# Identity turns on TensorE during the weight-row load, and an earlier copy of the turned rows in slot 2

### Which function is being tuned?

```python
h = tok_w[x]                                         # 16 sequences x 128 tokens x 128
xn = layernorm(h)
Q, K, V = xn @ Wq.T, xn @ Wk.T, xn @ Wv.T            # 64, 64, 128 wide
dist = max(|Q|^2 + |K|^2 - 2 Q K^T, 0)
h = h + softmax(-dist / (2 lam^2)) @ V
xn = layernorm(h)
leaf = soft_tree(sigmoid(xn @ rw.T + rb))            # 8 leaf weights for each token
y_e = gelu(xn @ w1[e] + b1[e]) @ w2[e] + b2[e]       # 8 experts, 128 -> 512 -> 128
out = h + sum_e leaf[e] * y_e
```

### What does the change do?

TensorE turns the identity 18 times once the identity is there, ahead of its wait for the weight rows; the identity turns ahead of the first normalized rows become 24 instead of 15. In slot 2 ScalarE copies the next group's turned rows between the gelu and the high part, no longer behind the high part.

```diff
@@ scalar @@
                         gelu(*ahead)
                     if s == 1 and g > 0:
                         leaves_turned(g)
+                    if c and s == 2:
+                        turned(c)
                     if ahead[0] < G:
                         high(*ahead)
                     if c:
-                        if s == 2:
-                            turned(c)
                         if s == 3:
@@ tensor @@
             mm, turn = nc.tensor.matmul, nc.tensor.transpose
+            def fill(count):
+                for i in range(count):
+                    turn(hid[1][:, N + i % 4 * P:N + i % 4 * P + P], ident[:, :], ident[:, :])
+
             pe.wait_ge(ident_ready, 1)
+            fill(18)
             pe.wait_ge(rows_in, 16 * 6)
             turn(hid[1][:, 0:P], wkq_rows[:, :], ident[:, :])
@@ tensor @@
-            def fill(count):
-                for i in range(count):
-                    turn(hid[1][:, N + i % 4 * P:N + i % 4 * P + P], ident[:, :], ident[:, :])
-
             first, second = HALVES
-            fill(15)
+            fill(24)
             norm_turn(0, first)
```

### What does the profiler show before the change?

One profiled execution on the slowest core, in us unless ns is written; L12 is line 12 of the kernel. 1 busy time (PEld: TensorE's weight loads), 2 busy tenths in 40 slices (PEclk: granted clock), 3 DMA queues, 4 the chain that ended last, 5 costly groups with the idle time before them and its releaser, 6 DMA issues.

```text
span 225.7 us, 3081 instructions
## 1 busy us (share of the span) xinstructions
PE 214.8 (95%) x1045; PEld 176.7 (78%) x1045; DVE 176.6 (78%) x327; ACT 166.7 (74%) x253; POOL 91.5 (41%) x71
## 2 busy tenths in 40 slices
PE   0998899999999999999999999999999999999995
PEld 0976776888678887888888888888888888888885
DVE  3568689999796798775997798776997775999644
ACT  2078889989587777779687777779687787756840
POOL 4756709969688220203078420203073200222220
PEclk9999999999999999999999999999999999999999
DMA  2299318000001006600001006600000005700001
GB/s 43 62 305 374 100 54 322 0 3 0 0 0 35 15 0 189 232 4 1 0 1 35 15 0 190 232 3 0 0 1 0 3 0 182 241 0 3 0 0 47
DMA packets 11966, 15.18 MB, mean 67 GB/s; under 512 B 1888, under 2 KB 8623, under 8 KB 11951
## 3 DMA queue, kind: packets, MB, share of 16 engines
q1 hardware_dynamic: 10942, 13.80, 18.8%
q0 software_dynamic: 512, 1.05, 1.7%
q10 hardware_dynamic: 496, 0.15, 0.3%
HBM read 13.87 MB, written 1.11 MB: 66 GB/s over the span
## 4 chain that ended last, share of the span: by engine, by line
PE 88%; ACT 3%; DVE 3%; issue 1%; SPq 1%; POOL 1%; DMA 1%; ACTq 0%; POOLq 0%
PE hid L947 12%; PE hid L952 12%; PE hid L948 12%; PE y L987 12%; PE y L988 12%; PE y L992 12%; PE hid L1013 2%; PE pa L896 2%; PE hid L998 2%; PE y L982 2%; PE pa L905 1%; PE pa L887 1%; PE pa L926 1%; PE pa L920 1%; PE pa L880 1%
## 5 line engine op out<-in xcount | busy, mean ns | idle before, releaser
L521 ACT ACTIVATE g_full<-hid,small_t 128x512 f32<-128x512 f32 x120 | 80.3, 688 | 30.6 <-PE hid L952 27.1
L711 DVE TENSOR_TENSOR g_lo<-g_full,g_hi 128x1024 fp32r<-128x1024 f32 x60 | 81.9, 1366 | 15.0 <-ACT g_hi L531 14.2
L406 POOL TENSOR_TENSOR acc<-acc,part 128x512 f32<-128x512 f32 x23 | 33.9, 1475 | 88.3 <-DVE part L721 88.3
L947 PE MATMUL hid<-x_hi,w_hi 128*128 128x512 f32 (+1 forms) x132 | 53.0, 402 | 0.8 <-ACT x_hi L501 0.8
L952 PE MATMUL hid<-x_lo,w_hi 128*128 128x512 f32 (+1 forms) x132 | 50.5, 386 | 0.0
L948 PE MATMUL hid<-x_hi,w_lo 128*128 128x512 f32 (+1 forms) x132 | 50.5, 383 | 0.0
L987 PE MATMUL y<-g_hi,w_hi 128*128 128x512 f32 x120 | 48.5, 404 | 0.0
L988 PE MATMUL y<-g_hi,w_lo 128*128 128x512 f32 x120 | 46.9, 391 | 0.0
L531 ACT ACTIVATE g_hi<-g_full 128x1024 fp32r<-128x1024 f32 x39 | 41.3, 1060 | 1.1
L992 PE MATMUL y<-g_lo,w_hi 128*128 128x512 f32 x120 | 37.2, 391 | 0.0
L399 POOL TENSOR_TENSOR w_lo<-w_raw,w_hi 128x512 fp32r<-128x512 f32 x15 | 26.0, 1750 | 9.5 <-DVE xn L630 7.3
(11 more groups left out here) (121 smaller groups left out, 211.1 us busy)
## 6 DMA issues: line engine op xcount, KB each, us to landing
leaf_bc<-leaf_scratch SPq DMA_DIRECT2D x16, 512.0 KB, 5.4
w_raw<-in_L_ffn_w_dram SPq DMA_DIRECT2D x16, 256.0 KB, 5.9
out_dram<-h SPq DMA_DIRECT2D x3, 256.0 KB, 7.1
h<-in_L_tok_w_dram,ids_cols POOLq DMA_INDIRECT x12, 3.3
out_dram<-h SPq DMA_DIRECT2D x2, 64.0 KB, 1.6
out_dram<-h ACTq DMA_DIRECT2D x2, 64.0 KB, 1.6
wv_rows<-in_L_attn_Wv_dram SPq DMA_DIRECT2D x1, 64.0 KB
h<-in_L_tok_w_dram,ids_first POOLq DMA_INDIRECT x4, 2.5
```

Of the source, the lines that this page charges most:

```text
L406: nc.gpsimd.tensor_tensor(acc[:, :], acc[:, :], part[:, e % 2, :], ALU.add).then_inc(added, 1)
L521: last = nc.scalar.activation(to[:, t * N:(t + 1) * N], hid[u % 2][:, t * N:(t + 1) * N], ACT.Gelu, bias=b1_t(e, kp * UT + t))
L711: dve.tensor_tensor(g_lo[:, u % HS, :], g_full[:, u % 2, :], g_hi[:, u % HS, :].bitcast(f32), ALU.subtract).then_inc(g_lo_done, 1)
L947: mm(dst, w_hi, x_hi[:, toks], start=True, stop=False)
```

### How fast was the old version?

| what | value |
|---|---|
| time, median of 3 runs | 227.49 us (227.06 to 227.96) |
| profiled execution: its own time | 227.49 us |
| profiled execution: its span | 225.7 us |
| TensorE busy | 214.8 us (95%) |
| VectorE busy | 176.6 us (78%) |
| ScalarE busy | 166.7 us (74%) |
| GpSimd busy | 91.5 us (41%) |
| TensorE's share of the chain that ended last | 88% |
| high part on ScalarE, mean of one (39 of them) | 1060 ns |

### What happened to the run time?

The edit hardly moved the run time (-0.14%).

The kernel after the change takes 226.97 us (median of 22 runs, 226.94 to 227.21) against 227.33 us before (22 runs, 226.94 to 227.96). The ratio is 0.9986, with a 95% interval of 0.9980 to 0.9991: faster by 0.36 us between the medians, where 1.3 us had been forecast. The fastest runs of both are alike (226.94 us); what is gone is most of the spread of the kernel before. The profiled execution took 226.99 us with a span of 225.2 us; the one of before took 227.49 us with 225.7 us, so it lay 0.16 us above its own median.

A forecast was written before the change was run, and what follows sets the result against it. TensorE was taken to set the time in the expert loop (95% of the span). From 227.49 us, 0.9 for the start and 0.4 for slot 2 came off, giving 226.2 us, between 225.3 and 227.3.

The forecast's parts named there:

- the stall goes: 0.4 us: Slot 2, group 0: copying the turned rows ahead of the high part removes TensorE's 0.40 us idle, gaining 0.4 us.
- the price of the later high part: Slot 2: the high part comes 0.58 us later, but its matmuls follow only two slots on.
- The turns during the load: Start: 18 early turns of 0.23 us fill the time to about 5.7 us, hardly delaying the weight rows.
- The doubling: Start: TensorE's pace, beginning at 1.6 us, doubles near 6.7 us; 24 turns then end near 9.4 us, ahead of xn.
- The slower kernel that the forecast feared: Start: pace not doubled before the 24 turns, which take 5.5 us; time 229.1 us; chance of slower 0.08.
- about 0.9 us to reach the loop: Start: gains of 0.48 and 0.46 us, of which about 0.9 us was expected to reach the expert loop.
- the turns of xn: Start: the pair of turns ends at 9.99 us instead of 10.47, gaining 0.48 us.
- The four identity turns ahead of the keys: Start, before the key matmul: these turns take 0.46 us instead of 0.92, gaining 0.46 us.

### Why the forecast gain of 1.3 us was 0.9 us too high

**Main cause of the outcome.** The change gains only 0.36 us (227.33 to 226.97) because only its identity turns reach the end. With them alone the kernel takes 227.01 us, with the slot-2 order alone 227.33, against 227.28 us for the kernel before, run beside them. The order does what it should: it takes a stall away, and TensorE reaches slot 9 of group 0 about 0.65 us sooner. There it waits 0.57 us for VectorE's copy of the turned probabilities, which stands behind two weight casts of 1.5 us each. With one of the casts moved behind that copy, the same order is worth 0.51 us (226.83 to 226.32). So the gain of slot 2 is lost in the queue of VectorE; this is shown. Of the 0.9 us that are missing, about 0.4 belong to this step (0.4 forecast, 0.04 measured) and about 0.6 to the start of the kernel (0.9 forecast, 0.27 measured). That the time still lies between the 225.3 and 227.3 us of the forecast comes from the width of that range.

**The step "the stall goes: 0.4 us" failed.** The forecast counted TensorE's stall for the copied rows in slot 3 as gained in full once ScalarE copies them ahead of the high part. At that place the gain is there, and larger: the key matmul follows the matmul before it after 0.23 us (36.74 to 36.97) instead of 0.79 (37.28 to 38.07). The forecast looked for the price of the later high part two slots on, and that part was right: with the order alone VectorE's copy starts 45.73 us after the first keys reach ScalarE, before the change 45.71 us. It did not ask which other engine had no slack. In the trace of before the last matmul ahead of slot 9's product started at 57.94 us, so TensorE was there at 58.18 us by the 0.24 us after which the product follows where it waits for nothing (56.74 to 56.98 us with the cast moved); VectorE's copy ended at 57.48 + 0.68 = 58.16 us, and the product started at 58.21 us: the two chains were equally late. TensorE's matmuls showed no wait there, and that was taken for room; it was a tie. The sign of it stood in another row, that of the product's first weight load, which waited 0.31 us for the copy. To shorten one of two chains that tie gains nothing.

**The turns during the load: right.** The early identity turns were to fill the time up to the weight rows' landing, with TensorE's pace (the distance between its turns) doubled ahead of the first normalized rows, xn, and so it is: 18 turns end at 5.5 us, the next 24 take 0.12 us each, and TensorE then waits 0.66 us for xn. The doubling, forecast for about 6.7 us, came at about 5.3 us in this trace. The slower kernel that the forecast feared, with the pace not doubled in time, did not come in any of the traces. The Trainium skill, "TensorE: Matmul & The Clock Gate", Part 1, says that the default state is throttled and that activity releases the throttle; the turns of this case agree in their pace, 0.22 us each right after the idle start and 0.12 us later, though the granted clock reads 1.00 in both stretches.

**The step "about 0.9 us to reach the loop" was mis-sized.** It is what the early turns were to save up to the expert loop. In the two traces it is 0.54 us: the first keys reach ScalarE at 11.23 us instead of 11.77. Of its two terms, the turns of xn were right: their result is read at 10.06 us instead of 10.50, 0.44 us where 0.48 was forecast. The four identity turns ahead of the keys were to give 0.46 us, and their stretch gave 0.10: from the turned rows to the keys it is 1.17 us after (11.23 - 10.06) and 1.27 us before (11.77 - 10.50). They run beside ScalarE's 0.38 us copy of the turned rows, for which the keys must wait in any case; when TensorE is quick the keys start at 10.50 us, right behind that copy (10.06 + 0.38 = 10.44). These are ScalarE's timelines of the start, before and then after:

```profile
10.50 0.38 ACT L467 ACTIVATE xn_t<-pa 128x256 f32<-128x256 f32 x1 [5.90 <-PE pa L880]
11.77 0.38 ACT L472 ACTIVATE k_side<-pa 64x256 f32<-64x256 f32 x1 [0.89 <-PE pa L887]
```

```profile
10.06 0.38 ACT L467 ACTIVATE xn_t<-pa 128x256 f32<-128x256 f32 x1 [5.45 <-PE pa L887]
11.23 0.38 ACT L472 ACTIVATE k_side<-pa 64x256 f32<-64x256 f32 x1 [0.79 <-PE pa L894]
```

**One trace was taken for all runs.** The 0.54 us belong to a run of the kernel before of 227.49 us, which was also the median of the three runs that the forecast started from; more runs gave 227.33 and 227.28 us. Over 29 runs the kernel before spreads from 226.90 to 227.90 us, and so does the slot-2 order alone (226.97 to 227.87); with the new identity turns the spread shrinks (the whole change 226.94 to 227.21, these turns alone 226.96 to 227.40). The moment at which the pace doubles is not the same in each run: in the profiled run before the four turns ahead of the keys were still slow, with 1.05 us; with the order alone they took 0.86 us. Where it falls behind the turns of xn, it costs time: this pair took 0.64 us in the trace of before and 0.44 us after the change. With the early turns, which begin at 1.5 us in all four traces that have them, it falls between about 4.4 us (these turns alone) and 7.2 us (the whole change with the cast moved), each time ahead of xn at about 9.6 us. The Trainium skill, in the same section of that page, says that the transition moves from run to run; these traces agree. That the fastest runs of before doubled ahead of xn fits their time, equal to that of the changed kernel, but no trace of such a run was taken. So the typical worth of the identity turns is 0.27 us (227.28 to 227.01), and what they buy is above all a steadier time.

### What carries over to other kernels?

Where a stall of one engine is to be taken away, follow that engine to its next meeting with each other engine and compare the ends there, not the waits of one row: a wait of zero can be a tie. Look at the weight loads too; here one showed the wait that the matmuls did not. Then treat both chains together; here a reordering that brought TensorE about 0.65 us ahead was worth 0.04 us alone and 0.51 us once one cast had been put behind the copy that was awaited. And where part of a time varies from run to run, size a gain by the median of the runs, not by the one that the profile caught.

### What did the runs show of the hardware?

The granted clock reads 1.00 in all stretches of all traces, also where the identity turns take 0.22 us each instead of 0.12; only the distance between the turns shows the change of pace. In the trace after the change it came at about 5.3 us, with TensorE turning since 1.5 us; in that before it came behind 10.9 us, with TensorE turning since 5.7 us.

VectorE's weight cast takes 0.42 us where GpSimd is idle and 1.5 us where GpSimd works. From the timelines after the change, VectorE and then GpSimd:

```profile
49.58 0.42 DVE L754 CAST w_hi<-w_raw 128x512 fp32r<-128x512 f32 x1
...
53.42 1.52 DVE L754 CAST w_hi<-w_raw 128x512 fp32r<-128x512 f32 x1
54.85 1.52 DVE L754 CAST w_hi<-w_raw 128x512 fp32r<-128x512 f32 x1
```

```profile
44.41 3.96 POOL L399 TENSOR_TENSOR w_lo<-w_raw,w_hi 128x512 fp32r<-128x512 f32 x2
50.75 1.67 POOL L406 TENSOR_TENSOR acc<-acc,part 128x512 f32<-128x512 f32 x1 [2.38 <-DVE part L721]
52.37 2.28 POOL L399 TENSOR_TENSOR w_lo<-w_raw,w_hi 128x512 fp32r<-128x512 f32 x1
54.61 1.48 POOL L399 TENSOR_TENSOR w_lo<-w_raw,w_hi 128x512 fp32r<-128x512 f32 x1
```

The quick cast falls into GpSimd's idle time, from 48.37 to 50.75 us; the two slow ones fall into its subtractions, and each ends 0.28 or 0.29 us after the subtraction that it overlaps (54.94 after 54.65 us, 56.37 after 56.09 us). The Trainium skill, "SBUF — State Buffer", Who interferes with whom, names a cast among the VectorE operations that can contend with GpSimd for a shared pair of ports, where one waits for the other's whole instruction; the trace agrees, by those ends. No run took GpSimd's work away, so the cause is read from these rows alone. Had both casts run in 0.42 us, the copy that TensorE waited for would have come about 2 us sooner: an estimate from these rows, not tried.
